# Two routing stages of a transformer block: shorter selection on VectorE, four shared-expert products moved among the expert pairs

### What is the reference?

```python
scores = sigmoid(x @ gate_w)                       # (2048, 64)
scores_b = scores + bias
gs = scores_b.reshape(-1, 8, 8)                    # 8 groups of 8 experts
group_scores = sum(top_k(gs, 2)[0], axis=-1)
gidx = top_k(group_scores, 4)[1]                   # 4 groups stay; ties: lower index first
tmp = where(score_mask_of(gidx), scores_b, -inf)
topk_ids = top_k(tmp, 6)[1]                        # 6 experts of each token
topk_w = scores at topk_ids, normalised, times 2.5
# each expert takes its first 96 tokens in order of token number
y = segment_sum(w * (silu(buf @ w_gate) * (buf @ w_up)) @ w_down)
shared = (silu(x @ ws_gate) * (x @ ws_up)) @ ws_down
x = x + 0.5 * (y + shared)
...
```

### What was edited?

The comparison of every group with every other, which took two comparisons of 1024 elements a partition, a multiplication by a constant mask and an addition, becomes 15 comparisons of 16 to 128 elements a partition, with "greater or equal" for the groups of lower number. The top six of each token: two large constants are put behind the 64 scores, so that the eight largest are those two and the top six, and one replacing search a tile (match_replace) marks them all. The key is then one operation over the marks, where it was built from the index of the sixth largest and several passes on DVE and POOL. Keys are fractions and are multiplied by 2048 at the end.

In the first layer the subtraction that splits the fourth part of the attention weights (dve_rest 3) is taken ahead of the routing, with its copy on ACT after tile 13, where it stood between the keys and the rounds. The shared multiplication of quarter 2 moves from round 2 to round 4, that of quarter 3 from round 10 to behind the indices. In the first layer a third of the upward products of quarter 2 is put behind the transposes of the keys. The four downward products of quarter 3 move from the end of the routing into the expert stage: two after the upward products of pair 0, two after the downward products of pair 0. The copies and stores on ACT follow them, and the first eight experts wait only for the copies made by then.

In the diff below, waits whose numbers alone change, buffer addresses, and the constants' table (from 272 to 144 columns, with each filler product on it issued twice) are left out.

```diff
 def pe_route(e, f):
     pe_shared_up(e, f, 0, (2,) if f.n else (1, 2))
     pe_shared_up(e, f, 1)
-    pe_shared_up(e, f, 2)
-    pe_keys(e, f)
+    if f.n:
+        pe_shared_up(e, f, 2)
+        pe_keys(e, f)
+    else:
+        pe_shared_up(e, f, 2, (0, 1))
+        pe_keys(e, f)
+        pe_shared_up(e, f, 2, (2,))
     pe_shared_down(e, f, 0)
     pe_shared_down(e, f, 1)
     pe_shared_up(e, f, 3)
-    pe_shared_down(e, f, 2)
-    pe_shared_down(e, f, 3, (0,))
+    pe_shared_down(e, f, 2, (0,))
     pe_first(e, f)
-    pe_shared_down(e, f, 3, (1, 2, 3))
+    pe_shared_down(e, f, 2, (1, 2, 3))
...
     e.wait_ge(s_buf[f.n][x % NB], 16 * (x // NB + 1))
     if x >= 2:
         e.wait_ge(f_bTs, 64 * f.n + x - 1)
-    else:
-        e.wait_ge(f_shc, 16 * f.n + NT)
+    if x < 8:
+        e.wait_ge(f_shc, 16 * f.n + (12, 12, 14, 16)[x // 2])
     for c in range(4):
         t = e.transpose(bank(x % 2)[:, CAP * c:CAP * c + CAP], f.buf[x % NB][:, 128 * c:128 * c + 128],
                         cst[0:CAP, C_ID:C_ID + CAP])
...
             pe_gate_up(e, f, st - 1)
         if st >= 2:
             pe_down(e, f, st - 2)
+        if st in (1, 2):
+            e.wait_ge(f_bTs, 64 * f.n + 2 * st + 2)
+            pe_shared_down(e, f, 3, (2 * st - 2, 2 * st - 1))
...
-    if not f.n:
-        act_cast(e, 3)
     act_shared_silu(e, f, 0)
     act_shared_silu(e, f, 1)
     act_shared_silu(e, f, 2)
     act_shared_down(e, f, 0)
     act_shared_down(e, f, 1)
...
     act_shared_silu(e, f, 3)
     act_shared_down(e, f, 2)
-    act_shared_down(e, f, 3)
...
             if q >= 2:
                 e.wait_ge(f_h, 32 * f.n + q - 1)
             e.activation(f.sg[q % 2][:, :], ps[1 + q % 2 * 2][:, 0, 0:3 * CAP], ACT.Silu).then_inc(f_sg, 1)
+            if q < 2:
+                act_shared_down(e, f, 3, (2 * q, 2 * q + 1))
...
         act_root(e, f1, g)
         for i in range(4 * g, 4 * g + 4):
             act_tile(e, f1, i)
-            if i in (5, 8, 10):
-                act_cast(e, (5, 8, 10).index(i))
+            if i in (5, 8, 10, 13):
+                act_cast(e, (5, 8, 10, 13).index(i))
...
     for r in range(2):
...
-    h3, l3, u3, gsum, rank, msk, neg = (flat(P3)[:, 128 * j:128 * j + 128] for j in range(7))
...
+    h3, l3, u3, gsum, rank, msk, neg = (t[:, :] for t in f.small)
...
     G3 = gsum.rearrange("p (i g) -> p i g", g=NG)
-    ga = G3.unsqueeze(2).to_broadcast([128, NT, NG, NG])
-    gb = G3.unsqueeze(3).to_broadcast([128, NT, NG, NG])
...
-    def r4(ap):
-        return ap.rearrange("p i (g j) -> p i g j", j=NG)
...
-    e.tensor_tensor(r4(P1), ga, gb, ALU.is_gt)
-    e.tensor_tensor(r4(P2), ga, gb, ALU.is_equal).then_inc(f_step, 1)
...
-    e.tensor_tensor(P2, P2, cE(C_LM), ALU.mult).then_inc(f_step, 1)
...
-    e.tensor_tensor(P1, P1, P2, ALU.add).then_inc(f_step, 1)
...
+    def above(g, j, k):
+        return P1[:, :, NG * g + j:NG * g + k], G3[:, :, j:k], G3[:, :, g:g + 1].to_broadcast([128, NT, k - j])
...
+    for g in range(NG):
+        if g:
+            e.tensor_tensor(*above(g, 0, g), ALU.is_ge)
+        t = e.tensor_tensor(*above(g, g, NG), ALU.is_gt)
+    t.then_inc(f_step, 1)
...
     e.tensor_reduce(rank, grp(P1), AX, ALU.add).then_inc(f_step, 1)
     dve_shared_mul(e, f, 0)
...
     e.tensor_scalar(msk, rank, float(KG), None, ALU.is_lt).then_inc(f_step, 1)
...
     e.tensor_scalar(neg, msk, BIG, -BIG, ALU.mult, ALU.add).then_inc(f_step, 1)
...
-    e.tensor_tensor(grp(P1), s8, neg.unsqueeze(2).to_broadcast([128, 128, 8]), ALU.add).then_inc(f_step, 1)
...
+    e.tensor_tensor(PM[:, :, 0:E].rearrange("p i (g j) -> p i g j", j=8), s8.rearrange("p (i g) j -> p i g j", g=NG),
+                    neg.rearrange("p (i g) -> p i g", g=NG).unsqueeze(3).to_broadcast([128, NT, NG, 8]), ALU.add)
+    e.memset(PM[:, :, E:E + 2], BIG).then_inc(f_step, 1)
...
     for i in range(NT):
-        t = e.max(f.V8[:, i, :], P1[:, i, :])
+        t = e.max(f.V8[:, i, :], PM[:, i, :])
     t.then_inc(f_step, 1)
...
-    e.tensor_tensor(P3, P1, bE(f.V8[:, :, K - 1]), ALU.is_gt).then_inc(f_step, 1)
...
     for i in range(NT):
-        t = e.max_index(f.I8[:, i, :], f.V8[:, i, :], P1[:, i, :])
+        t = e.match_replace(PM[:, i, :], f.V8[:, i, :], PM[:, i, :], MARK)
     t.then_inc(f_step, 1)
...
+    e.scalar_tensor_tensor(out=P1, in0=PM[:, :, 0:E], scalar=MARK, in1=bE(cst[:, C_TK:C_TK + 16]),
+                           op0=ALU.is_equal, op1=ALU.add).then_inc(f_step, 1)
     dve_shared_mul(e, f, 1)
...
-    e.tensor_copy(f.i6[:, :], f.I8[:, :, K - 1]).then_inc(f_step, 1)
-    e.tensor_tensor(SEL, P1, bE(f.V8[:, :, K - 1]), ALU.is_equal)
...
-    e.tensor_tensor(P2, cE(C_IE), bE(f.i6[:, :]), ALU.is_le).then_inc(f_step, 1)
...
-    e.tensor_tensor(P2, P2, SEL, ALU.mult).then_inc(f_step, 1)
...
-    e.scalar_tensor_tensor(out=P1, in0=P2, scalar=float(T), in1=W, op0=ALU.mult, op1=ALU.add).then_inc(f_step, 1)
...
-    if not f.n:
-        dve_rest(e, 3)
...
     e.wait_ge(f_kT, f.n + 1)
     src = ps[2][:, :, :].rearrange("p a b -> p (a b)")
...
             e.match_replace(f.keyT[:, :], f.lst[:, 8 * r:8 * r + 8], src, 0.0).then_inc(f_cnd, 1)
         src = f.keyT[:, :]
         if r == 3:
...
-        if r == 2:
+        if r == 4:
             dve_shared_mul(e, f, 2)
-        if r == 10:
-            dve_shared_mul(e, f, 3)
...
     e.wait_ge(f_cnd, 24 * f.n + 23)
-    e.tensor_copy(f.cand[:, :], f.lst[E:128, ::-1]).then_inc(f_cnd, 1)
+    e.tensor_scalar(f.cand[:, :], f.lst[E:128, ::-1], float(T), None, ALU.mult).then_inc(f_cnd, 1)
     e.wait_ge(f_cnd, 24 * f.n + 24)
-    e.tensor_tensor(f.first[:, :], f.lst[0:E, :], f.cand[:, :], ALU.max).then_inc(f_fst, 1)
+    e.scalar_tensor_tensor(out=f.first[:, :], in0=f.lst[0:E, :], scalar=float(T), in1=f.cand[:, :],
+                           op0=ALU.mult, op1=ALU.max).then_inc(f_fst, 1)
     e.wait_ge(f_fT, f.n + 1)
     e.tensor_scalar(f.tokf[:, :], bank(4)[0:CAP, 0:E], float(T), float(T), ALU.is_gt, ALU.mult).then_inc(f_tokd, 1)
     e.wait_ge(f_tokd, 2 * f.n + 1)
     e.scalar_tensor_tensor(out=f.tok[:, :], in0=f.tokf[:, :], scalar=float(T), in1=bank(4)[0:CAP, 0:E],
                            op0=ALU.add, op1=ALU.subtract).then_inc(f_tokd, 1)
+    dve_shared_mul(e, f, 3)
...
 def dve_experts(e, f):
     for q in range(E // 2 + 1):
...
         for i in range(4 * g, 4 * g + 4):
             dve_tile(e, f1, i)
-    for c in range(3):
+    for c in range(4):
         dve_rest(e, c)
     dve_route(e, f1)
...
 def pool_route(e, f):
-    SC, SB, P1, P2, SEL, W, P3 = [r[:, :, :] for r in f.R]
-    tk = cst[:, C_TK:C_TK + 16].unsqueeze(2).to_broadcast([128, NT, E])
...
-    e.tensor_scalar(W, P3, float(T), None, ALU.mult).then_inc(f_pst, 1)
...
-    e.tensor_tensor(W, W, tk, ALU.add).then_inc(f_pst, 1)
...
-    e.tensor_tensor(SEL, P2, P3, ALU.add).then_inc(f_pst, 1)
...
+    SC, SB, P1, P2, SEL, W = [r[:, :, :] for r in f.R]
...
+    e.tensor_scalar(SEL, f.PM[:, :, 0:E], MARK, None, ALU.is_equal).then_inc(f_pst, 1)
...
     e.tensor_tensor(P2, SC, SEL, ALU.mult).then_inc(f_pst, 1)
     e.wait_ge(f_dens, 3 * f.n + 3)
     e.tensor_tensor(W, P2, f.den[:, :].unsqueeze(2).to_broadcast([128, NT, E]), ALU.mult).then_inc(f_pst, 1)
```

More of the change, by code:

```diff
@@ L34 @@
 NU = 4 * B
-R_MASK, R_V8, R_GT, R_EQ, R_KEY = 14, 15, 16, 20, 21
-R_GTT, R_REST, R_SEL, R_SELW, R_WTS = 1, 2, 3, 4, 5
+R_MASK, R_V8, R_REP, R_KEY = 12, 13, 14, 15
+R_SEL, R_SELW, R_WTS = 1, 2, 3
+MARK = 2.0e38
 NP = 8
-C_ID, C_LM, C_IE, C_TK, C_N = 0, 128, 192, 256, 272
+C_ID, C_TK, C_N = 0, 128, 144
 def shape_constants():
@@ L45, in shape_constants @@
     c[:, C_ID:C_ID + 128] = np.eye(128)
[L46 to L49, removed]
+    c[:, C_TK:C_TK + 16] = (T - (np.arange(NT)[None, :] * 128 + p[:, None])) / T
     rot = DH // 2
@@ L209, in __init__ @@
                 assert o + 4 * 2048 <= A1 + 32 * KB
-                f.R = [at(f"R{j}", A2 + 4 * KB * j, [128, NT, E]) for j in range(7)]
+                f.R = [at(f"R{j}", A2 + 4 * KB * j, [128, NT, E]) for j in range(6)]
+                f.small = [at("sg", A2 + 24 * KB + 512 * j, [128, NT * NG]) for j in range(7)]
+                f.PM = at("PM", A2 + 28 * KB - 256, [128, NT, E + 2])
                 f.keyT = at("keyT", A2 + 32 * KB, [128, T // 2])
@@ L221, in __init__ @@
                 f.V8 = at("V8", A3 + 768, [128, NT, 8])
-                f.I8 = at("I8", A3 + 1280, [128, NT, 8], U32)
-                f.i6 = at("i6", A3 + 2304, [128, NT])
                 f.den = at("den", A3 + 2368, [128, NT])
@@ L320, in pe_keys @@
             P1 = f.R[2][:, :, :].rearrange("p i e -> p (i e)")
-            e.wait_ge(f_step, 21 * f.n + R_KEY)
+            e.wait_ge(f_step, 15 * f.n + R_KEY)
             e.wait_ge(f_hs, 4 * f.n + 2)
@@ L527, in pe_fill @@
             bk = turn(e, ("fill", len(filled)), a_fill, len(filled))
-            e.matmul(bk[:, 0:C_N], ident, cst[:, :], start=True, stop=True).then_inc(a_fill, 1)
+            e.matmul(bk[:, 0:C_N], ident, cst[:, :], start=True, stop=True)
```

(97 more changed lines are left out.)

### What does the profiler show before the change?

One profiled execution on the slowest core, in us unless ns is written; L12 is line 12 of the kernel. 1 busy time (PEld: TensorE's weight loads), 2 busy tenths in 40 slices (PEclk: granted clock), 3 DMA queues, 4 the chain that ended last, 5 costly groups with the idle time before them and its releaser, 6 DMA issues.

```text
span 1362.5 us, 25891 instructions
## 1 busy us (share of the span) xinstructions
PE 1210.2 (89%) x10188; PEld 775.7 (57%) x10188; DVE 625.4 (46%) x1154; ACT 513.1 (38%) x1302; POOL 501.6 (37%) x407
## 2 busy tenths in 40 slices
PE   7999998888996878999999999889999998898880
PEld 5535766666674644655655655464336766576650
DVE  6993222122224767767667775513980212221220
ACT  3312111111112377887798787731122111111100
POOL 0123455555552463432342232000304555454544
PEclk9998999999997988999999999969998999998995
DMA  9996999999978763434344444122845999999957
GB/s 348 344 407 220 306 340 338 344 333 322 329 190 246 221 166 93 109 97 127 89 109 117 118 109 101 53 104 77 339 170 175 342 341 342 338 343 332 326 82 135
DMA packets 146199, 307.26 MB, mean 226 GB/s; under 512 B 17568, under 2 KB 50720, under 8 KB 146080
## 3 DMA queue, kind: packets, MB, share of 16 engines
q1 hardware_dynamic: 112368, 237.26, 51.8%
q0 software_dynamic: 23808, 57.69, 18.7%
q10 hardware_dynamic: 9904, 10.68, 2.3%
HBM read 222.47 MB, written 61.87 MB: 209 GB/s over the span
## 4 chain that ended last, share of the span: by engine, by line
PE 52%; DMA 25%; DVE 11%; ACT 4%; issue 3%; POOL 2%; SPq 2%; DVEq 0%; POOLq 0%; ACTq 0%
PE ps L369 10%; DMA out<-osb,tok 7%; DMA ya_d<-osb,tok 6%; DMA buf<-xn_d,tok 6%; PE ps L385 6%; PE ps L434 5%; PE ps L477 4%; PE ps L465 4%; PE ps L445 4%; PE ps L491 3%; PE ps L420 3%; DMA yc_d<-osb,tok 2%; PE ps L317 2%; PE ps L352 2%; PE ps L316 2%
## 5 line engine op out<-in xcount | busy, mean ns | idle before, releaser
L369 PE MATMUL ps<-bufT,gu 128*64 128x96 f32 x6144 | 300.2, 260 | 0.0
L369 PEld LDWEIGHTS ps<-bufT,gu 128*64 128x64 f32 x6144 | 289.7, 176 | 8.9 <-issue 1.8
L1021 DVE TENSOR_SCALAR osb<-ps,gt 96x512 f32<-96x512 f32 x128 | 94.2, 746 | 270.4 <-PE ps L385 73.0
L1104 DVE TENSOR_REDUCE Mx<-ps 128x1 f32<-128x512 f32 x256 | 170.5, 684 | 75.2 <-PE ps L445 74.8
L694 ACT COPY bufT<-ps 128x384 f32<-128x384 f32 x128 | 60.9, 477 | 345.8 <-PE ps L352 345.8
L739 ACT ACTIVATE ps<-ps,Mx 128x512 f32<-128x512 f32 x256 | 175.1, 686 | 38.3 <-DVE Mx L1104 37.5
L385 PE MATMUL ps<-wd,h 64*96 64x512 f32 x768 | 180.4, 602 | 3.2 <-DVE osb L1021 3.2
L752 ACT ACTIVATE PT<-ps 128x512 f32<-128x512 f32 x256 | 158.7, 621 | 58.7 <-PE ps L465 57.2
L1233 POOL DMA_INDIRECT buf<-xn_d,tok x128 | 127.7, 998 | 94.5 <-issue 60.9
L445 PE MATMUL ps<-St 96*128 96x512 f32 x256 | 119.3, 483 | 15.2 <-ACT ps L739 13.4
L1014 DVE TENSOR_TENSOR h<-sg,ps 128x288 f32<-128x288 f32 x64 | 29.1, 455 | 211.7 <-PE ps L369 211.7
(11 more groups left out here) (157 smaller groups left out, 1568.8 us busy)
## 6 DMA issues: line engine op xcount, KB each, us to landing
gu<-in_L_ffn_w_gate SPq DMA_DIRECT2D x64, 768.0 KB, 13.3
gu<-in_L_ffn_w_up SPq DMA_DIRECT2D x64, 768.0 KB, 15.7
wd<-in_L_ffn_w_down SPq DMA_DIRECT2D x64, 768.0 KB, 17.9
St<-HL SPq DMA_DIRECT2D x192, 128.0 KB, 2.4
wqk<-wp_d SPq DMA_DIRECT2D x32, 512.0 KB, 5.3
xn_d<-XN SPq DMA_DIRECT2D x24, 256.0 KB, 4.4
X<-in_L_attn_X SPq DMA_DIRECT2D x4, 1024.0 KB, 10.5
ya_d<-X SPq DMA_DIRECT2D x4, 1024.0 KB, 18.5
```

The lines of the kernel that those rows point to most:

```text
L369: t = e.matmul(bk[64 * k:64 * k + 64, CAP * j:CAP * j + CAP], gu[:, 2 * k + m, c, j:F:3], f.bufT[(2 * q + k) % 4][:, c, :], start=(c == 0) ...
L1021: e.tensor_scalar(f.osb[x % 4][:, :], bank(4 + x % 2)[0:CAP, :], f.gt[:, x % 8:x % 8 + 1], None, ALU.mult).then_inc(f_ev, 1)
L1104: e.tensor_reduce(Mx[:, qt, hl:hl + 1], bank((4, 5, 7)[n % 3]), AX, ALU.max, negate=True).then_inc(a_max, 1)
```

### How fast was the old version?

| | |
|---|---|
| time, median of 3 runs | 1371.77 us (1364.7 to 1382.42) |
| time of the profiled execution | 1364.89 us, its span 1362.5 us |
| PE busy in the span | 1210.2 us (89%) |
| DVE busy | 625.4 us (46%) |
| ACT busy | 513.1 us (38%) |
| POOL busy | 501.6 us (37%) |
| DMA | 307.26 MB, mean 226 GB/s |
| mean granted TensorE clock | 0.949 of full speed |
| chain of work that ended last | PE 52%, DMA 25%, DVE 11%, ACT 4%, issue 3% |

### Did it help?

About level: a run takes 0.49% more time than it did.

The changed kernel takes 1377.9 us (median of 42 runs, 1365.77 to 1399.11) against 1367.87 us for the kernel before (median of 42 runs, 1362.08 to 1389.3). The ratio is 1.0049, with a 95% interval of 1.0028 to 1.007: about 7 us slower. The ratio compares the fast runs alone while the medians hold all of them, and the profiled execution of the changed kernel (1394.13 us) was one of the slow ones, with 44 us of half clock at the end of the attention where the kernel before shows 20 us. "Half clock" is the lower of the two levels of the clock that TensorE is granted, 1.2 GHz in place of 2.4 GHz. Pairs of experts are counted from 0.

The account below looks back on a forecast made before the run. It took VectorE, limited by TensorE, to bound the routing and transfers the later pairs: indices 7.5 and 8 us sooner, 8.4 us of products added, net 0 to 4 us a layer, about 4 us off 1371.77: 1368 us, range 1355 to 1379.

Parts of the forecast that it names:

- VectorE was on the path: Both routings, sigmoid to token indices: VectorE runs almost without a gap and the gathers wait for the indices; no single size.
- the rank: First routing, VectorE: four full passes of about 1.2 us each become 15 small ones of about 2 us together, saving 2.8 us.
- the replacing search: Selection on VectorE in the routing: taken to last as long as the index search it replaces.
- 7.5 us was said: End of the routing: token indices come about 7.5 us sooner in the first, about 8 us in the second.
- the time from the indices to pair 0 would stay: From the token indices to the first pair of experts: the prediction gave no separate term for this stretch.
- the products cost 8.4 us among the pairs: First two pairs, where TensorE is full: four downward products of 2.1 us each add 8.4 us.
- the transfers would absorb part of it: Later in the expert stage: transfers set the pace, so each layer was given a net gain of 0 to 4 us.
- The way named for a slower time: Expert stage: second scatter waits for every shared store, holding GpSimd's queue and the pairs 5 us a layer; about 1382 us.
- the copy on ScalarE, of the subtraction taken ahead of the routing, may delay the sigmoid by 1 us: Ahead of the first routing: the remainder leaves the path, but its copy on ScalarE may delay the sigmoid by 1 us.

### Why was the prediction wrong?

It foresaw a small gain, 1368 us from 1371.77 us; the change costs about 7 us (ratio 1.0049). The time itself lies in the range of 1355 to 1379 us, by 1 us and not for the reasons given; the direction does not.

**The main cause: four downward products of the shared expert were moved behind the waits that they used to fill.** In the kernel before five downward products stood ahead of the transpose of the token numbers and three between it and the first pair; in the changed kernel one and three, and four among the pairs. Between the sigmoid and the multiplication of pair 2 (pairs counted from 0) TensorE has the same work in every kernel traced, 92 us in the first layer and 88 to 89 us in the second, counted at full clock. In the kernel before it idles for only 2.7 us in the first layer and 5.1 us in the second. So TensorE bounds this stretch, and moving work within it can't shorten it by more than that; it can open gaps. The changed kernel has 8.5 us of idle time there in the first layer (waits for the gathers of 4.43, 1.01 and 1.10 us among it), and in the second 21.7 us run at half clock (the lower of the clock's two levels, 1.2 GHz of 2.4) instead of 8.2 us, after a wait of 3.52 us for VectorE. Pair 2 is 6.3 and 6.8 us late. Both directions were tried: the move of the products alone, made in the kernel before, took 1391.06 us, 21 us more than the kernel before beside it; the change with the shared expert's order as before took 1361.15 us against 1365.59 us beside it, a ratio of 0.9961 (0.9899 to 1.0023) where the change has 1.0049, some 12 us less. With the four products alone put back, behind the transpose of the token numbers and not ahead of it, the first layer was mended (pair 2 97.1 us after the sigmoid, 98.1 us before the change) and the second was not (109.7 us, 98.3 us before), since its wait for VectorE of 3.51 us and the half clock after it stayed.

**That VectorE was on the path: only half true.** VectorE did run without gaps, and the saving came as reckoned: the rank at 2.2 us where 2 us was said, the replacing search as long as the index search, the indices 8.9 us sooner in the first layer (7.5 us was said) and 6.6 us in the second (8 us was said). But TensorE ran almost without gaps beside it. With the shorter selection alone VectorE waited 4.59 us for TensorE at the transposes of the keys and 6.29 us at that of the token numbers, the indices came 0.8 and 2.1 us sooner, and pair 2 0.7 and 1.1 us. An engine without gaps isn't the only bound if its neighbour has none either.

**That the time from the indices to pair 0 would stay: wrong, and it was left out of the sum.** It was 17.4 and 17.7 us and became 22.5 and 20.9 us. In the first layer the indices were no longer what the gathers waited for: the store of the routing weights, issued at 97.1 us, landed at about 111 us, 2 us after the indices, and the weights of pair 5, whose load waits for that store, were then moved beside the gathers. That this late landing costs, the run with the four products put back doesn't show: its store was as late, and pair 2 of its first layer came 1.0 us sooner than in the kernel before. In the second layer TensorE did three products at half clock in that time, 2.07 us a step instead of 1.12. So pair 0 gained 3.7 and 3.3 us, not 7.5 to 8.

**That the products cost 8.4 us among the pairs: mis-sized.** They cost 10.1 us in either layer (steps of 10.3 and 13.1 us between the pairs instead of 5.2 and 8.0), since the transposes after each two wait 0.78 us for ScalarE's copy, as they share its banks.

**That the transfers would absorb part of it: the step with the wrong sign.** The prediction's own terms, 7.5 to 8 us gained and 8.4 us added, came to nothing or a loss, and a net gain of 0 to 4 us a layer was then taken because the transfers pace the later pairs. They don't take a delay back. In every trace the last pair follows pair 2 by much the same time, 262.6 to 265.0 us without the move and 259.6 to 266.5 us with it, while pair 2 itself comes anywhere between 97.1 and 111.7 us. At the last pair the changed kernel was still 9.5 and 5.7 us late; with the filler products in their old size, 8.0 and 0.4 us. So most of the loss stayed, and one layer of four took it back. Why it stays is argued and not tested: the loads go into slots that the first pairs free, so they come later too, and in 25 us from 79.3 us after the sigmoid of the first layer the transfers were busy 46% of the time instead of 56%. From pair 0 on no wait of TensorE is for weights; most are for gathered rows (24.3 us in the first layer before), which GpSimd asks for in turn with the scatters.

**The way named for a slower time did occur, without the price named.** The second scatter, which waits for every shared store, was to hold GpSimd's queue and so the pairs by 5 us a layer. GpSimd did stand idle before it for 9.3 and 8.0 us, where it was 0.3 us before:

```profile
143.23 1.43 POOL L1269 DMA_INDIRECT yb_d<-osb,tok  x1 [0.30 <-issue]
```

```profile
158.49 1.43 POOL L1254 DMA_INDIRECT yb_d<-osb,tok  x1 [9.31 <-DVE osb L1012]
```

The profile names VectorE there, but the last shared store landed at 157.6 us, 0.9 us before the scatter. Yet pairs 3 to 5 follow at steps of 8.0 us as before, and from pair 2 to the last pair the traces with the held scatter take 264.6 us in the mean, those without it 264.0 us. So 5 us are not seen; a smaller part of the loss can be its.

**That the copy on ScalarE, of the subtraction taken ahead of the routing, may delay the sigmoid by 1 us: not seen.** The first sigmoid ended at 45.67 us before and at 50.64 us in the changed kernel. But 10.2 us at half clock lie ahead of it, which cost 5.1 us, and the kernel with the move of the products alone, in which that subtraction stays where it was, shows the same 10.2 us and 50.74 us.

**TensorE's clock belongs to the same cause.** In the first layer half clock adds 0.5 us of the 6.3 us. In the second it adds 6.8 us (half of 21.7 less 8.2 us), the whole of the lateness there, and it comes from the wait. With filler products (products whose results nobody uses) in the two gaps, the busy time at half clock shrank to 5.9 and 7.1 us, and pair 2 came 1.0 and 3.4 us sooner, as the fillers took 3.7 and 3.0 us themselves. The whole time shows no gain: 1373.6 us at a ratio of 1.007. The change also halved the size of the kernel's own fillers; with the old ones the kernel took 1374.99 us at a ratio of 1.0047, so they aren't the cause.

Not settled: how much of the later landing of the gathers belongs to the store of the weights and how much to the load beside them (an earlier store was not tried), and what the held scatter costs by itself.

### What carries over to other kernels?

When one engine's chain without gaps seems to set the end, add up the busy time of its neighbour over the same stretch: if that has no gaps either, shortening the first buys little until work leaves the stretch. Work that seems to be in the way ahead of a wait may be what fills the wait; moved behind it, it is paid in full, and the gap may take the clock with it. A delay of the first stages isn't taken back by transfers that set the pace later, if those transfers start later for it: here the last pair followed pair 2 by about 264 us, however late pair 2 was.

### What did the hardware show that was not expected?

A wait of 3.5 us on TensorE was followed by 34 us of half clock, although TensorE was busy through it but for 0.8 us: seven products of 4 us in place of 2.1 us, in the changed kernel with the four products put back. In the changed kernel itself a wait of 3.52 us was followed by 20.5 us of it. The Trainium skill, "TensorE: Matmul & The Clock Gate", Part 1, says that the throttled clock is the default state and that activity releases it, and gives two levels, 1.2 and 2.4 GHz. The traces agree with the two levels (1.12 us a step at full clock and 2.07 us at half); that the clock stayed low for 34 us of products was not expected, and no run here shows what would have released it sooner.

The store of the routing weights, 64 values for each of 2048 tokens, took 14 us from its issue to its landing in the first layer, in the kernel before (13.8 us) as in the changed one (13.9 us); in the second layer it took 4.3 and 4.2 us. The transfers moved 343 GB/s beside it in the first layer before, and 187 GB/s in the second. Before, the later indices hid it.

The same subtraction of 1536 elements a partition took 3.91 us on VectorE while GpSimd multiplied beside it, and 1.76 us before the routing.
